# ViT tower: the attention front of a chunk cut into blocks of 128 channels, in image order

**Profiler page.** One profiled execution on the slowest core, in us unless ns is written; L12 is line 12 of the kernel. 1 busy time (PEld: TensorE's weight loads), 2 busy tenths in 40 slices (PEclk: granted clock), 3 DMA queues, 4 the chain that ended last, 5 costly groups with the idle time before them and its releaser, 6 DMA issues.

```text
span 480.0 us, 8059 instructions
## 1 busy us (share of the span) xinstructions
PE 420.5 (88%) x3022; PEld 288.2 (60%) x3022; DVE 318.9 (66%) x645; ACT 184.5 (38%) x363; POOL 144.0 (30%) x139
## 2 busy tenths in 40 slices
PE   6769966957774997889889899999999999999995
PEld 5645735625632764556656576776776776776774
DVE  5886597598586664996698666566566565663353
ACT  5575445133242435332234433433433433433311
POOL 1186219446064040322264224223223223200000
PEclk9988897877756798999999999999999999999999
DMA  8901400000000000500054004004004000000001
GB/s 279 369 2 61 205 0 0 1 1 2 0 0 0 1 1 1 185 1 1 27 209 182 0 1 182 1 1 182 0 0 180 0 0 0 1 0 2 2 33 73
DMA packets 7742, 26.24 MB, mean 55 GB/s; under 512 B 2030, under 2 KB 2510, under 8 KB 6558
## 3 DMA queue, kind: packets, MB, share of 16 engines
q1 hardware_dynamic: 7678, 25.82, 14.6%
q0 software_dynamic: 32, 0.00, 0.0%
HBM read 24.50 MB, written 1.32 MB: 54 GB/s over the span
## 4 chain that ended last, share of the span: by engine, by line
PE 63%; DVE 21%; ACT 5%; issue 5%; DMA 3%; SPq 1%; POOL 1%; DVEq 0%; ACTq 0%
PE bank L1223 19%; PE bank L1224 19%; PE bank L1225 19%; DMA wst<-wqkv 3%; DVE front L1137 2%; DVE odd_chunk L1015 2%; PE bank L1459 2%; DVE front_weights L1039 2%; DVE front L1124 2%; DVE front L1145 2%; PE bank L1515 2%; DVE H L1175 1%; ACT Y L725 1%; DVE odd_chunk L815 1%; DVE odd_chunk L1145 1%
## 5 line engine op out<-in xcount | busy, mean ns | idle before, releaser
L1015 DVE SCALAR_TENSOR_TENSOR odd_chunk<-bank,odd_chunk 128x384 f32<-128x384 f32 (+1 forms) x96 | 53.3, 555 | 80.7 <-PE bank L1225 75.3
L707 ACT ACTIVATE front_weights<-odd_chunk 128x384 f16<-128x384 f32 (+1 forms) x96 | 50.3, 524 | 114.6 <-DVE odd_chunk L1015 114.6
L1039 DVE TENSOR_TENSOR front_weights<-odd_chunk,front_weights 128x384 f16<-128x384 f32 (+1 forms) x96 | 65.3, 680 | 23.5 <-ACT front_weights L707 22.8
L613 POOL TENSOR_TENSOR odd_chunk<-y2T,front 128x384 f32<-128x384 f32 (+1 forms) x42 | 50.4, 1233 | 99.3 <-DVE odd_chunk L815 35.6
L1223 PE MATMUL bank<-wh,front_weights 128*128 128x256 f16 x288 | 78.5, 273 | 1.8 <-DVE front L917 1.2
L1225 PE MATMUL bank<-wh,front_weights 128*128 128x256 f16 x288 | 78.5, 273 | 0.0
L1224 PE MATMUL bank<-wl,front_weights 128*128 128x256 f16 x288 | 78.5, 273 | 0.0
L697 ACT ACTIVATE odd_chunk<-bank 128x384 f32<-128x384 f32 (+1 forms) x96 | 46.1, 480 | 79.0 <-PE bank L1225 78.7
L1223 PE MATMUL bank<-odd_chunk,wh 128*128 128x384 f16 (+1 forms) x192 | 65.2, 340 | 8.0 <-DVE odd_chunk L1015 5.6
L1224 PE MATMUL bank<-odd_chunk,wh 128*128 128x384 f16 (+1 forms) x192 | 65.4, 341 | 0.0
L1225 PE MATMUL bank<-odd_chunk,wl 128*128 128x384 f16 (+1 forms) x192 | 65.0, 338 | 0.0
(11 more groups left out here) (203 smaller groups left out, 738.9 us busy)
## 6 DMA issues: line engine op xcount, KB each, us to landing
wst<-w SPq DMA_DIRECT2D x8, 1024.0 KB, 4.8
wst<-w SPq DMA_DIRECT2D x8, 512.0 KB, 5.6
front<-score_rows SPq DMA_DIRECT2D x6, 576.0 KB, 6.3
front<-xT SPq DMA_DIRECT2D x4, 576.0 KB, 8.7
wst<-wqkv SPq DMA_DIRECT2D x1, 1536.0 KB, 14.8
front<-xT SPq DMA_DIRECT2D x3, 384.0 KB, 4.9
out_patch<-front SPq DMA_DIRECT2D x3, 384.0 KB, 2.4
wst<-tok_w SPq DMA_DIRECT2D x3, 256.0 KB, 4.2
```

The lines of the kernel that those rows point to most:

```text
L613: ins = G.tensor_tensor(X32[:, k, a:a + w], y2T[:, k, a:a + w], sB[:, par, a:a + w], ALU.mult)
L707: A.activation(Hh[:, (par + c) % 2, m, 0:w], Tt[:, m % 2, 0:w], ACT.Copy).then_inc(h_hi, 1)
L1015: V.scalar_tensor_tensor(out=Tt[:, m % 2, 0:w], in0=hidden_bank(static, e, i, 1)[:, 0:w], scalar=ST_ / (SXS * SW), in1=sg[:, m % 2, 0:w], ...
L1039: V.tensor_tensor(Hl[:, (par + c) % 2, m, 0:w], Tt[:, m % 2, 0:w], Hh[:, (par + c) % 2, m, 0:w], ALU.subtract).then_inc(h_lo, 1)
```

**Old kernel.**

- median of 3 runs: 483.91 us (480.16 to 484.24)
- profiled execution, its time and its span: 481.81 us, 480.0 us
- busy: TensorE, VectorE, ScalarE, GpSimd: 420.5, 318.9, 184.5, 144.0 us
- GpSimd: twelve low halves of expert weights, with their scaling: 15.0 + 8.9 us
- GpSimd: additions of the sigmoid, 1.40 to 1.49 us each: 14.3 us in all
- VectorE: low half of 1024 and of 512 weight columns: 1.2 and 0.69 us
- VectorE: decay fill; products with the gate's scores: 1.7; 3.0 us

**Task.**

```python
h = layernorm_affine(concat([cls, patches @ W + b]) + pos)      # token stage
h = concat([cls_tok, h])
y = layernorm(h)
q, k, v = y @ Wq + bq, y @ Wk + bk, y @ Wv + bv                 # 8 heads x 64 channels
attn  = softmax_over_heads(sum_d(q * k) * d ** -0.5)
state = decay * state + (1 - decay) * attn * v                  # recurrence over the 38 tokens of an image
out = (q * state + sigmoid(q * aug_param)) @ Wo + bo
h = h + layernorm_affine(out)
xt = layernorm(h)
scores = softmax(xt @ wg)                                       # 8 experts, each takes its top 1024 tokens
routed = xt[chosen] * score
h = h + scatter_add((silu(routed @ w1) * (routed @ w3)) @ w2)
```

**Change tried.** The recurrence part of a chunk is done per block of 128 channels: spread, gating product, scan, product with the queries, sigmoid and halves follow one another for block 0, then block 1, and so on. The tokens within a chunk are put in image order when they are transposed (T), so that projections, gating and scan read them contiguously, and the product with the queries writes patch order. The output product of a chunk is summed block by block, in four halves of banks 4 and 5. VectorE takes over the addition of the sigmoid and all low halves of weights, in 512-column pieces (J) for the experts; GpSimd keeps the norms and the high halves. The projections of chunks 1 and 2 are cut into q, k and v stages. Expert 0's tokens are scaled before their transpose instead of after it. Spread has one bank (3), the transposes T, G and X and the gate logits share one bank (7). Pixels of chunk 0 are loaded and multiplied first, the constants later, and the second down product of expert 0 (D1) is now in the stage lists.

```diff
-        PE_ORDER = """A0 W1 A1 B0 T0 W2 W0 Q00 A2 Q01 B1 Q02 Q03 T1 S0 Q10 W3 B2 Q11 R0 V0 T2 Q12 P0
- Q13 S1 O0 Q20 Q21 R1 V1 Q22 N0 G0 K0 Q23 M0 P1 O1 S2 X0 N1 G1 R2 V2 H00 H01 K1
- P2 M1 H02 X1 O2 N2 H03 H10 D0 H11 G2 H12 K2 M2 X2 H13""".split()
-        ACT_ORDER = """A0 W1 W0 A1 B0 W2 T0 Q00 Q01 A2 B1 Q02 Q03 T1 W3 L0 Q10 Q11 R0 B2 Q12 P0 Q13 T2
- L1 Q20 R1 Q21 O0 N0 Q22 P1 G0 Q23 O1 L2 N1 X0 R2 H00 H01 G1 P2 H02 X1 H03 D0
- O2 H10 N2 H11 G2 H12 X2 H13""".split()
-        DVE_ORDER = """A0 B0 F2 C0 U1 U2 W0 W2 A1 W1 T0 B1 C1 Q00 A2 U3 W3 Q01 Q02 Q03 T1 S0 L0 Q10 B2 C2 Q11
-                    R0 V0 Y0 Q12 Q13 P0 T2 S1 L1 O0 Q20 N0 Z0 Q21 R1 V1 Y1 Q22 P1 G0 Q23 S2 O1 N1 Z1 L2
-                    X0 R2 V2 Y2 H00 H01 G1 P2 H02 X1 O2 H03 N2 Z2 H10 H11 D0 G2 H12 X2 H13""".split()
-
-
-        HIGH_AT = "Q10 Q21".split()
-        WEIGHTS_AT = "T2 S1 L1 O0 Q20 G0".split()
-        NEXT_WEIGHTS_AT = "Z1 R2 H01 P2 H10 D0".split()
+        PE_ORDER = """F20 F21 T00 T01 Q00 Q01 S00 Q02 S01 T10 Q03 S02 T11 S03 q10 k10 A0 v10 V00 q11 k11 V01 v11 S10 q12 k12 V02
+                   v12 S11 T20 O00 q13 k13 V03 v13 O01 S12 T21 S13 O02 O03 A1 q20 k20 V10 v20 q21 k21 v21 S20 q22 k22 V11
+                   v22 G00 S21 G01 q23 k23 V12 O10 M0 v23 S22 O11 S23 V13 X00 O12 X01 O13 H00 H01 A2 V20 H02 H03 V21 G10 D0
+                   O20 G11 M1 V22 O21 V23 X10 O22 X11 H10 O23 H11 H12 H13 D1 G20 G21 M2 X20 X21""".split()
+        ACT_ORDER = """F2 W1 U0 U1 U2 B0 T00 T01 U3 E0 q00 v00 q01 v01 q02 B1 v02 T10 q03 v03 T11 L0 q10 A0 v10 B2 q11 v11 P00
+                    q12 P01 v12 T20 q13 P02 v13 T21 P03 L1 A1 q20 v20 q21 v21 q22 N0 P10 v22 G00 G01 q23 P11 v23 K0 X0 P12
+                    X00 X01 P13 L2 H00 A2 H01 N1 H02 P20 H03 G10 G11 P21 K1 X1 P22 X10 X11 P23 H10 H11 H12 N2 H13 G20 G21
+                    K2 X2 X20 X21""".split()
+        DVE_ORDER = """F10 A0 F11 B0 F20 C0 F21 W0 W1 U1 T00 T01 U2 A1 Q00 B1 C1 Q01 A2 B2 Q02 T10 C2 E0 Q03 T11 U3 L0 Q10
+                    R00 Q11 R01 P00 Q12 T20 R02 P01 Q13 R03 P02 T21 P03 L1 J00 O0 N0 Q20 J01 Z0 Q21 R10 J02 P10 Q22 J03 R11
+                    P11 Q23 G0 R12 J04 P12 X00 X01 R13 J05 P13 L2 O1 H00 N1 H01 Z1 H02 R20 H03 P20 R21 P21 G1 R22 P22
+                    X10 X11 R23 P23 H10 J10 H11 J11 J12 O2 N2 H12 J13 Z2 J14 H13 J15 G2 X20 X21""".split()
+        POOL_ORDER = "A0 C0 T0 A1 C1 A2 T1 C2 T2 I0 O0 I1 Z0 O1 Z1 O2 Z2".split()
 ...
-        TOK_PLACE = [(s // 2, s % 2) for s in range(SLOTS)]
-        TOK_DONE = [max(s for s in range(SLOTS) if TOK_PLACE[s][0] == b_) + 1 for b_, _ in TOK_PLACE]
+        TOK_PLACE = [(0, 0), (0, 1), (1, 0), (1, 1), (3, 0), (3, 1), (4, 0), (5, 0), (5, 1), (7, 0)]
+
+        FIRST_TOKENS = (1, 2, 4, 6, 7, 9)
 ...
-            return bank[3 + i // 2][:, (i % 2) * E:][:, 0:E]
+            return bank[4 + i // 2][:, (i % 2) * E:][:, 0:E]
+
+        def by_image(cols):
+
+            return cols.rearrange("p (b t) -> p b t", t=TC)
+
+        def image_cols(t, s, c):
+
+            if s == 0:
+                return t[:, 0:NSP]
+            off, a = NSP if c == 0 else 0, (s - 1 - TPC * c) * P // B
+            return t[:, off:off + CW].rearrange("p (b t) -> p t b", t=TC)[:, a:a + P // B]
+
+        def by_patch(cols):
+
+            return cols.rearrange("p (t b) -> p b t", b=B)
+
+        def yT_bank(c, k):
+
+            return bank[7] if c else bank[(6, 2)[k]]
+
+        def attn_T_out():
+            return bank[3][0:2 * HEADS, :].bitcast(F16)
 ...
-                elif stage[0] == "P":
-
-                    pool.wait_ge(sig_ready, c + 1)
-                    for m in range(0, MK, 2 if c == NCH - 1 else 1):
-                        pool.wait_ge(qs_ready, MK * c + m + 1)
-                        G.tensor_tensor(qk_[c % 2][:, m, 0:w], qk_[c % 2][:, m, 0:w], th_[c % 2][:, m, 0:w],
-                                        ALU.add).then_inc(o_ready, 1)
-                if stage in HIGH_AT:
-                    weights_hi(HIGH_AT.index(stage), HIGH_AT.index(stage))
-                for e, stages in ((0, WEIGHTS_AT), (1, NEXT_WEIGHTS_AT)):
-                    if stage in stages:
-
-                        i = stages.index(stage)
-                        part = wst[:, e, i * HID:(i + 1) * HID]
-                        pool.wait_ge(ew_hi, e + 1)
-                        G.tensor_scalar(part, part, SW, 0.0, ALU.mult, ALU.add).then_inc(ew_scaled, 1)
-                        pool.wait_ge(ew_scaled, 6 * e + i + 1)
-                        G.tensor_tensor(wl[:, e, i * HID:(i + 1) * HID], part, wh[:, e, i * HID:(i + 1) * HID],
-                                        ALU.subtract).then_inc(ew_lo, 1)
+                elif stage[0] == "I":
+                    weights_hi(c, c)
 ...
                 elif stage[0] == "R":
-                    off = NSP if c == 0 else 0
-                    if c:
+                    if m == 0:
+                        dve.wait_ge(v_read, MK * (c + 1))
+                    if c and m == 0:
 
                         steps.did(V.tensor_copy(Us[:, :, :, 0], STs[:, :, :, SEG - 1]))
-                    dve.wait_ge(v_read, MK * (c + 1))
-                    for m in range(MK):
-                        dve.wait_ge(aB_mm, MK * c + m + 1)
-                        aB = bank[3 + m % 2]
-                        if c == 0:
-                            steps.did(V.tensor_tensor(us2[:, m, :], aB[:, 0:NSP], vp[:, m, 0:NSP], ALU.mult))
-                        V.tensor_tensor(Us[:, m, :, 1:].rearrange("p b t -> p t b"),
-                                        aB[:, off:off + CW].rearrange("p (t b) -> p t b", b=B),
-                                        vp[:, m, off:off + CW].rearrange("p (t b) -> p t b", b=B),
-                                        ALU.mult).then_inc(u_ready, 1)
-                    if c == 0:
-                        steps.wait()
-                        steps.did(V.tensor_copy(sp_state[:, :, 0], us2[:, :, 0]))
-                        steps.then(V.tensor_tensor(sp_tmp[:], us2[:, :, 0], decay[:], ALU.mult))
-                        steps.then(V.tensor_tensor(sp_state[:, :, 1], us2[:, :, 1], sp_tmp[:], ALU.add))
+                    elif m == 0:
+
+                        dve.wait_ge(spec_mm, 1)
+                        V.tensor_tensor(sp_state[:], bank[4][:, 0:MK * NSP].rearrange("p (m t) -> p m t", t=NSP),
+                                        vp[:, :, 0:NSP], ALU.mult).then_inc(spec_read, 1)
+                        dve.wait_ge(spec_read, 1)
+                        steps.then(V.tensor_tensor(sp_tmp[:], sp_state[:, :, 0], decay[:], ALU.mult))
+                        steps.then(V.tensor_tensor(sp_state[:, :, 1], sp_state[:, :, 1], sp_tmp[:], ALU.add))
                         steps.did(V.tensor_copy(Us[:, :, :, 0], sp_state[:, :, 1:2].to_broadcast([P, MK, B])))
-                elif stage[0] == "V":
-                    steps.wait()
-                    dve.wait_ge(u_ready, MK * (c + 1))
-                    steps.then(V.tensor_tensor_scan(STt, DEC, U, 0.0, ALU.mult, ALU.add))
-                elif stage[0] == "Y":
-                    off = NSP if c == 0 else 0
-
-                    if c == 0:
                         steps.did(V.scalar_tensor_tensor(out=qk[:, :, 0:NSP], in0=q[:, :, 0:NSP], scalar=SO,
                                                          in1=sp_state[:], op0=ALU.mult, op1=ALU.mult))
-                    for m in range(MK):
-                        V.scalar_tensor_tensor(
-                            out=qk[:, m, off:off + CW].rearrange("p (t b) -> p t b", b=B),
-                            in0=q[:, m, off:off + CW].rearrange("p (t b) -> p t b", b=B), scalar=SO,
-                            in1=STs[:, m, :, 1:].rearrange("p b t -> p t b"), op0=ALU.mult,
-                            op1=ALU.mult).then_inc(qs_ready, 1)
-                    dve.wait_ge(qs_ready, MK * (c + 1))
+                        dve.wait_ge(dec_ready, 1)
+                    dve.wait_ge(aB_mm, n + 1)
+                    V.tensor_tensor(Us[:, m, :, 1:], by_image(bank[3][:, off:off + CW]),
+                                    by_image(vp[:, m, off:off + CW]), ALU.mult).then_inc(u_ready, 1)
+                    steps.wait()
+                    dve.wait_ge(u_ready, n + 1)
+                    a = m * B * SEG
+                    steps.then(V.tensor_tensor_scan(STt[:, a:a + B * SEG], DEC[:, a:a + B * SEG], U[:, a:a + B * SEG],
+                                                    0.0, ALU.mult, ALU.add))
+                    steps.then(V.scalar_tensor_tensor(out=by_patch(qk[:, m, off:off + CW]),
+                                                      in0=by_image(q[:, m, off:off + CW]), scalar=SO,
+                                                      in1=STs[:, m, :, 1:], op0=ALU.mult, op1=ALU.mult))
+                    dve.wait_ge(th_ready, n + 1)
+                    dve.wait_ge(act_step, min(n + 1, MK))
+                    V.scalar_tensor_tensor(out=qk[:, m, 0:w], in0=th[:, m, 0:w], scalar=SO / 2, in1=qk[:, m, 0:w],
```

(151 more changed lines are left out.)

338 lines of the change are left out of this document (169 added, 169 removed).

**Outcome.** Slower: a run takes 4.0% more time than it did.

| | before | after |
|---|---|---|
| median | 482.33 us (480.16 to 484.24, 4 runs) | 500.76 us (500.37 to 501.03, 4 runs) |
| ratio | | 1.0395, 95% interval 1.0344 to 1.0445: slower |
| profiled span | 480.0 us | 498.9 us |
| busy: TensorE, VectorE, ScalarE, GpSimd | 420.5, 318.9, 184.5, 144.0 us | 420.6, 318.2, 187.8, 104.4 us |

A forecast was written before the change was run, and what follows sets the result against it. TensorE was taken to bound the kernel from about 240 us on; in the front, a third of 29 us idle plus 18 us clock loss, about 16 us, would come back: 483.9 - 16 = 468 us, range 452 to 486.

The forecast's parts named there:

- where the kernel is bound: From about 240 us on TensorE bounds the kernel, busy for 174.4 of the last 180 us, and nothing there is changed.
- what VectorE's work would do: VectorE gains 12 us of work and gets 8 to 10 us back if GpSimd slows it, so its sum stays nearly level.
- the step from the gaps to the end: Between 60 and 160 us TensorE loses 29 us idle and 18 to its clock; a third, about 16 us, comes back.
- The waits that it named: TensorE waits for VectorE: 7.2 us in the spread for the gating product, once 6.0 us in the projections for the query-key product.
- the second down product as a help: Expert 0's second down product, now a filler in the front, speaks for more gain; no size was given.
- the rival: Block round trips and VectorE, 12 us fuller without relief from GpSimd's silence, limit the stretch: about 492 us; slower had chance 0.16.

**Why the prediction was wrong.**

**The main cause.** The stages stood in a bad order in the engines' fixed lists. With the lists alone rearranged, and the blocks, the image order, the bank map and the shift of work to VectorE left as they are, the kernel took 481.1 us instead of 500.8; the kernel before took 481.5 beside it (ratio 1.003, interval 0.9992 to 1.0067). So the 18 us lost come from the order and not from the block form. TensorE's waits for a block's low half, the round trips of that form, were 15.1 us between 60 and 220 us in the kernel after and 18.9 in the rearranged one of 485.0 us, so they do not explain the difference. In the last chunk, steps of expert 0 that only fill gaps stand ahead of steps that set the end of the front. Chunk 2 began its recurrence 2.9 us late, and its gate came 18.3 us late. What stays open is whether the block form is worth anything: with its best lists it is level with the kernel before, whose own lists nobody rearranged.

**Which entries did it.** Runs show three places, the third with two entries that they do not tell apart.

- ScalarE applied chunk 2's norm ahead of the silu of the last hidden block of expert 0's second chunk (H13). TensorE stood 8.8 us before the second down product, which needs that block, and then did the product ahead of the gate's transposes. With the hidden block first, the kernel took 495.0 us, 5.8 less.
- ScalarE applied chunk 1's norm ahead of the silu of a hidden block of the first chunk. With the block first, the kernel took 498.7 us, 2.0 less.
- VectorE had chunk 2's output norm behind two hidden blocks (H10 and H11) and three weight halves: a product finished at 171.7 us was read at 178.4. With these two moves, and the first down product moved behind the output product, the kernel took 491.8 us. With the norm and its residual put first as well, and the second down product behind the gate, it took 485.0. In that last list ScalarE's norm stands ahead of H13 once more: what had cost time was a product ahead of the gate that needed H13. Whether the early norm or the late down product brought the 6.8 us is not shown.

The last 3.9 us, with the gate stages behind the blocks, lie within the spread of the runs.

**Right: where the kernel is bound and what VectorE's work would do.** It was forecast that TensorE bounds the later part and that nothing changes there: from chunk 2's gate to the end the kernels took 296.6 and 297.2 us. It was forecast that VectorE gains 12 us of work and gets 8 to 10 back because GpSimd falls silent: its busy time is 318.2 us against 318.9. The means fell, the subtraction's from 1.13 to 0.56 us, that of the product with the queries from 1.12 to 0.82, the residual addition's from 0.67 to 0.48, because their slow instances are gone; the product with the queries took 0.81 to 1.63 us before and 0.81 to 0.85 after. About 2 us came another way that the forecast had no term for: the twelve gating products, which had written across the tokens and now write along them, took 6.6 us instead of 8.8. The first 160 us went as forecast in kind: TensorE busy for 73.2 us of 100 instead of 71.0, at a clock of 0.82 instead of 0.74, and chunk 0's output product 8.8 us earlier.

**Wrong: the step from the gaps to the end.** This is the step that failed. The forecast took a third of the idle time and of the clock loss between 60 and 160 us, 16 us, as time won at the end; the time grew by 18.4 us. The waits that it named did shrink: TensorE's for the gating product from 7.2 to 0.7 us, for the query-key product from 9.1 to 3.9 (60 to 220 us). But another stands in their place, 15.1 us for the low halves of the blocks ahead of the output product, and the step asks nothing about what happens to a gain on the way to the last chunk. Of the 8.8 us won in chunk 0, 1.8 were left in chunk 1 and none in chunk 2. The stretch that decides, from chunk 2's first gating product to its gate, took 44.5 us before and 59.8 after, and the prediction has no term for it, though all four lists were in the diff and the order of the hidden blocks, down products, output norms and gates could be read there.

**Wrong: the second down product as a help.** The second down product of expert 0, new in the front, was counted as a filler that speaks for more gain. A filler helps where its operands are ready in the gap. This one stood behind a wait of 8.8 us and ahead of the gate, and then took 5.6 us of the chain, 3.4 of them at the lower of TensorE's two clock levels (granted clock 0.50, after the 8.8 us without work), with a matmul of 256 columns every 0.21 us instead of every 0.11.

**Wrong: the rival.** The rival said that VectorE, fuller by 12 us, gets no relief and limits the stretch. It had the right direction and, at 492 us, less than half the size, but by another mechanism. VectorE had relief, and was busy for 98.2 us of the 160 between 60 and 220 us, against 119.7 before. Neither engine was the limit; they waited for each other.

**The rule behind it.** In the trace an engine's work that is ready does not pass what stands ahead of it and waits: ScalarE did nothing from 182.2 to 188.4 us, with the silu of the last hidden block ready (its product was summed at 178.5 us), because the application of the norm stood first. The Trainium skill, "Perfetto Trace Analysis", section "Per-instruction lifecycle: what the profiler-reported window actually captures", says that ScalarE, VectorE and GpSimd are "strict FIFO". For ScalarE the trace agrees, with these 6.2 us.

```profile
181.67 0.52 ACT L689 ACTIVATE front_weights<-front 128x384 f16<-128x384 f32 x1 [4.57 <-DVE front L1009]
188.41 1.58 ACT L723 ACTIVATE Y<-H,shift,rstd 128x256 f32<-128x256 f32 x3 [6.22 <-POOL shift L579]
189.90 0.47 ACT L679 ACTIVATE front<-bank 128x384 f32<-128x384 f32 x1
```

**A wrong turn of the study.** Moving the first down product behind the output product looked, from a 5.4 us wait of VectorE beside it, worth 4 to 6 us. It brought the gate of chunk 1 forward by 4.5 us and the end of chunk 2's output product by 2.7 us, and the kernel took 500.7 us, as before the move. In its new place the down product stood ahead of a hidden block, and VectorE waited 4.5 us for that block before it came to the output norm, which it read at 178.2 us instead of 178.4. A filler that is moved off one link of the chain can land on the next, and then the run shows nothing of what the first place cost.

**What to carry to other kernels.**

Where each engine works through a fixed list, a change of granularity is judged in the last unit of the pipeline: write the chain from its first step to the end, and look in every engine's list at what stands ahead of each link. A filler belongs behind every link of the chain that is ready before it, and only where its own operands are ready. Before blaming a slower form, move entries of the lists alone; here that gave all 18 us back.

**What the runs showed of the hardware.**

The relief of VectorE by a quiet GpSimd depends on where its operands lie. In the rows of 0 to 260 us, two operations of equal size, one with both tensors in SBUF (H from Y and H), one with one of them in a PSUM bank (Y from bank and vec). Before:

```profile
L1175 DVE SCALAR_TENSOR_TENSOR H<-Y,rstd,H 128x256 f32<-128x256 f32 x10 | 6.2, 674 | 0.2
...
L1168 DVE SCALAR_TENSOR_TENSOR Y<-bank,mean,vec 128x256 f32<-128x256 f32 x10 | 4.2, 477 | 0.0
```

After:

```profile
L1165 DVE SCALAR_TENSOR_TENSOR H<-Y,rstd,H 128x256 f32<-128x256 f32 x10 | 4.2, 476 | 0.0
L1158 DVE SCALAR_TENSOR_TENSOR Y<-bank,mean,vec 128x256 f32<-128x256 f32 x10 | 4.2, 477 | 0.1
```

The first fell from 674 to 476 ns, the second stayed at 477. The mean of 674 is made of two kinds of instances. In the kernel before, the four of chunk 0 ran while GpSimd worked on weights (94.1 to 97.3 us) and took 3.62 us; the three of chunk 1 ran with GpSimd silent and took 1.28:

```profile
94.39 3.62 DVE L1175 SCALAR_TENSOR_TENSOR H<-Y,rstd,H 128x256 f32<-128x256 f32 x4
...
129.41 1.28 DVE L1175 SCALAR_TENSOR_TENSOR H<-Y,rstd,H 128x256 f32<-128x256 f32 x3
```

The Trainium skill, "GPSIMD Engine Reference", section "1. Specifications", names contention with VectorE's instructions "in a 2-port perf mode or with two SBUF inputs". For the two inputs these rows agree; no run here shows the first case.

The scan cost little to cut: 12 scans of 416 took 13.7 us, 3 of 1664 took 11.7. A scan of 416 mostly took 1.02 us, and a quarter of one of 1664 at 3.62 us is 0.91.
